# Last batch of a graph layer: which triangle rows TensorE transposes, when, and into which banks

### What does this kernel compute?

```python
# x: (8, 1024, 512), adj: (1024, 1024) of zeros and ones; per batch:
h = maximum(layernorm(x), 0)
z_l, z_g, v = h @ W_lang.T, h @ W_grav.T, h @ W_V.T
zn  = z_l / max(norm(z_l), eps)
A_l = maximum(zn @ zn.T, 0) * not_eye
A_g = exp(-max(sq + sq.T - 2 * z_g @ z_g.T, 0) / (2 * sigma**2)) * not_eye
K_m = (A_m * adj) / max(rowsum(A_m * adj), eps)        # m = l, g
out = x + ((w * K_l + (1 - w) * K_g) @ v) @ W_O.T
```

### What was edited?

In the last batch rows 1 to 4 take the way by planes, with their splits, DMA transposes and merges; rows 5 to 7 are still transposed by TensorE, now into the four ring banks, ahead of products 1, 3 and 5. The products turn over four banks in place of two. Adjacency rows 4 to 7 are loaded at the batch's start into the space of W[0] and W[1]. Five v pieces in place of four come after the off pieces, and TensorE's wait for the low half of the last v now stands ahead of product 0. VectorE masks row s + 4 in step s in place of s + 3.

```diff
@@ -80,15 +80,16 @@
         return k == OFF - 1 or off_pieces[k + 1][1] != off_pieces[k][1]
 
 
+    RAW_FROM = 5
     raw_pieces = []
-    for i in range(1, T):
+    for i in range(RAW_FROM, T):
         for m in (L, G):
             for j in range(0, i, HB):
                 raw_pieces.append((m, i, j, min(HB, i - j)))
     RAW = len(raw_pieces)
     DG = 2 * T // HB
 
-    V_LATE = 4
+    V_LATE = 5
     H_BEHIND = 2
     COLT_AT = {False: 3, True: 2}
 
@@ -112,11 +113,11 @@
 
     def rows_ahead(last):
 
-        return 3 if last else 2
-
-    def late_v(last):
-
-        return {T - V_LATE: L, T - V_LATE + 1: G} if last else {}
+        return 4 if last else 2
+
+    LATE_MASK = {4: (2, L), 5: (2, G), 6: (3, L)}
+    LATE_MERGE = {4: ((L, 3),), 6: ((G, 3),), 7: ((L, 4), (G, 4))}
+    RAWS_BEFORE = {1: ((L, 5), (G, 5)), 3: ((L, 6), (G, 6)), 5: ((L, 7), (G, 7))}
 
     def z_behind(s):
 
@@ -125,7 +126,6 @@
 
     ROW_WRITE = 1
 
-    RAW1_AT = 8
     MASK_AT = {5: (0, L), 7: (0, G), 9: (1, L), 11: (1, G)}
     MERGE_AT = {6: (L, 1), 8: (G, 1), 14: (L, 2), 16: (G, 2)}
     SCALE_AT = {8: 0, 12: 1}
@@ -136,7 +136,7 @@
     AB = 2
     KT_DMA = 2 * 16
 
-    assert HALF == 2 and ZT == 2 * T and T % HB == 0 and RAW1_AT < OFF
+    assert HALF == 2 and ZT == 2 * T and T % HB == 0
     assert (len(order(False)) - T + ZT) % PM == 0 and (KC, T) == (4, 8)
 
     with ExitStack() as ctx:
@@ -150,7 +150,7 @@
         bank = [ctx.enter_context(nc.psum_tensor(f"bank{i}", [P, BANK], F32)) for i in range(8)]
         ring_bank, raw_bank, kv_bank = bank[0:PM], bank[PM:PM + 3], bank[PM + 3]
         colT_bank = kv_bank
-        product_banks = {False: [kv_bank] + raw_bank[::-1], True: [kv_bank, raw_bank[2]]}
+        product_banks = {last: [kv_bank] + raw_bank[::-1] for last in (False, True)}
 
 
         ident = sb("ident", [P, P])
@@ -266,6 +267,14 @@
 
             return (b * T + i) % AB, (b * T + i) // AB + 1
 
+        def adj_row(b, i):
+
+            if b == B - 1 and i >= 2 * AB:
+                held = W[(i - 2 * AB) // 2][:, i % 2, :, :].rearrange("p c d -> p (c d)").bitcast(F32)
+                return held[:, :], adj_cleared, i - 2 * AB + 1
+            n, turn = adj_turn(b, i)
+            return adjm[:, n, :], adj_ready[n], turn
+
         def planes_of(buffer, m, i):
 
             return buffer[:, 2 * m * i * P:2 * (m + 1) * i * P].rearrange("p (w j n) -> p w j n", w=2, j=i)
@@ -324,16 +333,9 @@
                       "h": (lo_ready["h"], 0), "z": (lo_ready["z"], 0)}
 
 
-        RAW4 = min(q for q, piece in enumerate(raw_pieces) if piece[1] == 4)
-
-        def raw_at(q, last):
-
-
-            if last and q >= RAW4:
-                turn = q - RAW4
-                return (ring_bank + raw_bank[0:2])[turn % (PM + 2)], None if turn < PM else RAW4 - 1 if turn < PM + 2 else q - PM - 2
-            n = 2 if last else 3
-            return raw_bank[q % n], q - n if q >= n else None
+        def raw_at(q):
+
+            return ring_bank[q % PM], q - PM if q >= PM else None
 
         def product_bank(i, last):
 
@@ -438,6 +440,8 @@
                 if last:
                     write_row(b)
                     load_rows(b)
+                    for i in range(2 * AB, T):
+                        sp.dma_start(adj_row(b, i)[0], adj[i * P:(i + 1) * P, :]).then_inc(adj_held[i - 2 * AB], 16)
                 if not last:
                     sp.wait_ge(full["diag"], nth(DG, b, 0))
                     for i in range(XL):
@@ -477,24 +481,20 @@
                                            plane[:, 0:4 * i * P]).then_inc(plane_landed, 16)
 
                 for i in range(AB, 2 * AB):
-                    if not last:
-                        transpose_planes(i - 1)
+                    transpose_planes(i - 1)
                     load_adj(b, i)
                 lag = KN if last else 2
                 for s in range(T + lag):
 
                     if s >= lag and last:
                         store(b, s - lag)
-                    if last:
-                        for i in {2: (4, 5), 3: (6,), 4: (7,)}.get(s, ()):
-                            load_adj(b, i)
                     if s < T:
                         transposes(s)
                     if not last and 0 < s < T - 1:
                         load_adj(b, s + 3)
                     if s >= lag and not last:
                         store(b, s - lag)
-                    if not last and s + 3 < T:
+                    if s + 3 < (RAW_FROM if last else T):
                         transpose_planes(s + 3)
                     if s >= lag:
                         next_xr(s - lag)
@@ -555,6 +555,13 @@
             for i in range(AB):
                 clear_diagonal(0, i)
 
+            def clear_held(i):
+
+                pool.wait_ge(adj_held[i - 2 * AB], 16)
+                d = adj_row(B - 1, i)[0][:, i * P:(i + 1) * P]
+                nc.gpsimd.affine_select(out=d, in_=d, compare_op=ALU.not_equal, fill=0.0, base=0,
+                                        pattern=[[-1, P]], channel_multiplier=1).then_inc(adj_cleared, 1)
+
             def split_planes(b, m, i):
 
                 if i > 1:
@@ -575,14 +582,17 @@
                     steps[0] = 0
                     for i in range(T):
                         layernorm(b + 1, i)
-                if not last:
-                    for m in (L, G):
-                        split_planes(b, m, 1)
-                for i in range(AB, T if last else T + AB):
-                    if not last and i < T:
+                if last:
+                    for i in range(2 * AB, T):
+                        clear_held(i)
+                for m in (L, G):
+                    split_planes(b, m, 1)
+                for i in range(AB, RAW_FROM if last else T + AB):
+                    if i < T:
                         for m in (L, G):
                             split_planes(b, m, i)
-                    clear_diagonal(b, i)
+                    if not last or i < 2 * AB:
+                        clear_diagonal(b, i)
 
             for b in range(B - 1):
                 batch(b, False)
@@ -666,15 +676,21 @@
                             exp_row(b, T - 1)
                             high_row(b, last, 1)
                         high("v", b, k, where["v", k][0])
+                        if last and k == T - 2:
+                            scale_language(b, 2)
                         if last and k == T - 1:
-                            scale_language(b, 2)
+                            high_row(b, last, 2)
+                            scale_language(b, 3)
+                        if last:
+                            for m, i in LATE_MERGE.get(k, ()):
+                                merge_planes(b, m, i)
                     if kind == "h":
                         high_h(b, k)
                         if k + 1 < T:
                             make_h(b + 1, k + 1, xl[:, (k + 1) % XL, :])
                     if kind == "off" and ends_row(k):
                         exp_row(b, off_pieces[k][1])
-                    if kind == "off" and k in MERGE_AT and not last:
+                    if kind == "off" and k in MERGE_AT:
                         merge_planes(b, *MERGE_AT[k])
                     if kind == "off" and k in SCALE_AT:
                         scale_language(b, SCALE_AT[k])
@@ -687,8 +703,8 @@
 
                     if s < T and not last:
                         high("z", b + 1, 2 * s, where["z", 2 * s][0])
-                    if s + 2 < T and last:
-                        high_row(b, last, s + 2)
+                    if s + 3 < T and last:
+                        high_row(b, last, s + 3)
                     for k in z_behind(s):
                         if not last:
                             high("z", b + 1, k, where["z", k][0])
@@ -845,12 +861,11 @@
                 if m == L and i > 2:
 
                     dve.wait_ge(k_split, nth(T, b, i - 3))
-                turn = adj_turn(b, i)
+                row, cleared, count = adj_row(b, i)
                 if m == L:
-                    dve.wait_ge(adj_ready[turn[0]], turn[1])
-                row = adjm[:, turn[0], :]
+                    dve.wait_ge(cleared, count)
                 scalar, op = ((0.0, ALU.max), (1.0, ALU.min))[m]
-                if i > 0 and not last:
+                if i > 0 and not (last and i >= RAW_FROM):
                     dve.wait_ge(merged[m], nth(T - 1, b, i - 1))
                     nc.vector.scalar_tensor_tensor(masked(m, i)[:, 0:i * P], masked(m, i)[:, 0:i * P], scalar,
                                                    row[:, 0:i * P], op, ALU.mult, accum_out=part[:, i, m, 0:1])
@@ -858,7 +873,7 @@
                     if (pm, pi) == (m, i) and last:
 
                         dve.wait_ge(raw_full, piece + 1)
-                        nc.vector.scalar_tensor_tensor(masked(m, i)[:, j * P:(j + n) * P], raw_at(piece, last)[0][:, 0:n * P], scalar,
```

(32 more changed lines are left out.)

### Where does the old version spend its time?

The page is one execution under the profiler, slowest core; times in us unless marked ns, Lnnn a source line. Parts: engine busy times, 40 slices in busy tenths (PEclk is TensorE's granted clock), DMA queues, the critical chain, the costliest instruction groups (busy, mean ns, idle before and its releaser), DMA issues.

```text
span 1255.0 us, 19606 instructions
## 1 busy us (share of the span) xinstructions
PE 1240.1 (99%) x7475; PEld 656.1 (52%) x7475; DVE 824.3 (66%) x2009; ACT 528.2 (42%) x769; POOL 276.4 (22%) x585
## 2 busy tenths in 40 slices
PE   7999999999999999999999999999999999999998
PEld 4465544655446554555446454465544655446653
DVE  5456776477754777457864678647876377763785
ACT  4334445244534345343462534524355244531331
POOL 3013231132402223032230313113222132400000
PEclk9999999999999999999999999999999999999999
DMA  6016478364874559653695637845478364971157
GB/s 252 1 34 139 89 182 184 108 151 97 196 177 119 121 111 206 153 145 76 139 205 164 120 82 164 192 133 139 89 171 198 99 144 101 201 180 61 51 114 189
DMA packets 337022, 171.76 MB, mean 137 GB/s; under 512 B 300960, under 2 KB 301088, under 8 KB 335904
## 3 DMA queue, kind: packets, MB, share of 16 engines
q1 hardware_dynamic: 336928, 170.51, 57.8%
HBM read 79.69 MB, written 16.84 MB: 77 GB/s over the span
## 4 chain that ended last, share of the span: by engine, by line
PE 88%; DVE 5%; issue 2%; DMA 2%; ACT 2%; SPq 0%; POOLq 0%; POOL 0%; ACTq 0%; DVEq 0%
PE bank L1011 66%; PE bank L1149 21%; DMA tri<-in_L_gnn_W_lang_dram 1%; DMA planeT<-plane 1%; ACT mask_g L720 1%; DVE mask_g L866 1%; ACT mask_l L720 0%; ACT mask_l L725 0%; PE bank L998 0%; DVE zT L757 0%; DVE mask_l L866 0%; DVE mask_g L855 0%; DMA adjm<-in_adj_dram 0%; DVE mask_l L855 0%; DVE xr L984 0%
## 5 line engine op out<-in xcount | busy, mean ns | idle before, releaser
L1011 PE MATMUL bank<-zT 128*128 128x128 f16 (+3 forms) x3456 | 380.2, 272 | 0.0
L1011 PE MATMUL bank<-hT,W 128*128 128x512 f16 x1536 | 341.6, 379 | 0.0
L1011 PEld LDWEIGHTS bank<-zT 128*128 128x128 f16 x3456 | 258.8, 98 | 123.6 <-DVE tri L916 0.3
L1149 PE MATMUL bank<-v,KT 128*128 128x512 f16 x1152 | 256.2, 379 | 0.3 <-DMA KT<-rows 0.3
L1011 PEld LDWEIGHTS bank<-hT,W 128*128 128x128 f16 x1536 | 150.1, 98 | 178.8 <-issue 0.6
L567 POOL COPY plane<-tri 128x256 uint16<-128x256 uint16 (+3 forms) x182 | 143.3, 823 | 258.6 <-DMA planeT<-plane 216.0
L1149 PEld LDWEIGHTS bank<-v,KT 128*128 128x128 f16 x1152 | 112.6, 98 | 135.8 <-issue 1.1
L725 ACT ACTIVATE mask_l<-mask_l,wr 128x1024 f32<-128x1024 f32 x64 | 73.4, 1147 | 231.3 <-DVE wr L875 231.3
L1011 PE MATMUL bank<-W,hT 128*128 128x512 f16 x768 | 168.4, 379 | 0.0
L757 DVE TENSOR_TENSOR zT<-bank,zT 128x512 f16<-128x512 f32 x128 | 87.3, 686 | 95.1 <-ACT zT L596 95.1
L880 DVE SCALAR_TENSOR_TENSOR mask_l<-mask_g,wr,mask_l 128x1024 f32<-128x1024 f32 x64 | 86.8, 1357 | 52.1 <-ACT mask_l L725 51.4
(11 more groups left out here) (96 smaller groups left out, 999.6 us busy)
## 6 DMA issues: line engine op xcount, KB each, us to landing
adjm<-in_adj_dram SPq DMA_DIRECT2D x64, 512.0 KB, 3.8
xr<-in_x_dram SPq DMA_DIRECT2D x64, 256.0 KB, 3.0
out_dram<-xr SPq DMA_DIRECT2D x64, 256.0 KB, 2.3
KT<-in_x_dram SPq DMA_DIRECT2D x56, 256.0 KB, 4.1
rows<-row_dram SPq DMA_DIRECT2D x8, 1024.0 KB, 5.5
v<-in_x_dram SPq DMA_DIRECT2D x4, 512.0 KB, 9.5
tri<-in_L_gnn_W_O_dram SPq DMA_DIRECT2D x4, 256.0 KB, 3.4
tri<-in_L_gnn_W_V_dram SPq DMA_DIRECT2D x4, 256.0 KB, 4.9
```

Of the source, the lines that this page charges most:

```text
L1011: last = nc.tensor.matmul(dst, lhs(pl), rhs(pr), start=at == 0, stop=at == n - 1)
L1149: last = nc.tensor.matmul(product_bank(i, last_batch)[:, :], KT_of[i % KN][:, pl, j, :], v[:, pr, j, :], start=at == 0, stop=at == T * len ...
```

### How long did it take before?

| what | us |
|---|---|
| median of 3 runs | 1259.3 (1257.1 to 1260.07) |
| the profiled execution | 1256.9 |
| its span in the profile | 1255.0 |
| TensorE busy in the span | 1240.1 (99%) |
| VectorE busy | 824.3 (66%) |
| ScalarE busy | 528.2 (42%) |
| GpSimd busy | 276.4 (22%) |
| TensorE busy from 1170 to 1255 us | 78.6 of 85 |
| VectorE busy from 1170 to 1240 us | 59.1 of 70 |

### What happened to the run time?

The edit cost 1.6% of the run time.

| what | before | after |
|---|---|---|
| median | 1258.86 us (1257.1 to 1260.07, 4 runs) | 1278.62 us (1277.76 to 1279.59, 4 runs) |
| ratio after to before, 95% interval | | 1.016 (1.0148 to 1.0172) |
| the profiled execution | 1256.9 | 1278.01 |
| its span | 1255.0 | 1276.3 |
| start of product 0 | 1203.35 | 1201.36 |

A forecast was written before the change was run, and what follows sets the result against it. TensorE was taken to bound the last batch. Product 7 ending at 1262.0, 10.3 us behind the 1251.7 of before, plus 2 us for VectorE's delay made 1259.3 + 12, about 1271 us, range 1265 to 1277.

The forecast's parts named there:

- two orders collide: Last batch: TensorE's and VectorE's orders put a whole chain of 11.3 us between products 4 and 5.
- its rival: Last batch: additions of products 1 and 2 pass the masks, KT transposes never held, 5.5 us gained, 1254 us; faster 0.03.
- The start of product 0: Last batch on TensorE: product 0 starts near 1201.8, as the transposes ahead of it are gone.
- From the mask of row 7 to the end of the addition behind it: VectorE, last batch: mask, low half, combine and addition take 6.6 us.
- the sum: Last batch: product 0 near 1201.8, product 4 at 1229.9, product 5 at 1246.4, product 7 ends at 1262.0, before 2 us added.
- the 2 us added for VectorE coming late to row 5: Last batch: VectorE reaches row 5 only after rows 3 and 4, which delays product 3 too; 2 us added.

### Why the forecast had the direction right and the size too small

The change makes the kernel 19.8 us slower (1258.86 to 1278.62 us, ratio 1.016, interval 1.0148 to 1.0172). The forecast was 12 us slower, with 1277 us as its upper end.

**The main cause** is that two orders collide. VectorE masks row 7 ahead of the addition of product 2; TensorE transposes the operand of that mask only behind product 4; and SyncE issues the transposes of row 5 only behind the store of product 2. So product 5 could not be prepared before product 4 had ended, and TensorE stood for 10.8 us ahead of it; product 3 was held for 6.0 us by VectorE's order alone, as the addition of product 0, which lets the transposes of row 3 go, came behind two rows' masks and combines, 13 us after product 0 had ended; and product 4 was held for 2.8 us by that order together with the buffer told of below. The kernel with VectorE's additions put ahead of its masks took 1264.9 us, the one with row 7 transposed one product earlier took 1269.7, and with both edits it took 1256.0 us, 0.9971 of the kernel before (0.9959 to 0.9984), with every other part of the change in place. From the start of product 0 to the end of product 7 the three took 54.9, 62.0 and 48.6 us, against 71.7 in the changed kernel and 48.4 in the kernel before. This is what the prediction named, and its rival, that the additions get past the masks and 5.5 us are gained, did not come about: VectorE idled for 12.8 us ahead of that mask, with the addition of product 2 behind it.

**What held.** The start of product 0 was forecast at 1201.8 and was 1201.36, as the transposes ahead of it had gone; that it came so close is in part luck, as in edits of the kernel that leave all ahead of product 0 alone it started anywhere from 1201.40 to 1204.75. From the mask of row 7 to the end of the addition behind it 6.6 us were forecast and 6.64 measured; for row 6 it was 9.3. Products 1 and 2 followed without a wait.

**The step that failed** is the sum behind it: it held the transposes of a row by the addition alone, put nothing for the buffer that the row's high and low halves are written to, and nothing for TensorE's clock behind a wait. From the first transpose of a row on TensorE to the product held behind it, it put 11.3 us: 0.2 to the mask, 6.6 to the end of the addition, 4.5 to the product. Product 7 was forecast to end at 1264.0 (1262.0 and the 2 us added for VectorE coming late to row 5), and VectorE's last addition began on it at 1273.0. The 9.0 us come in three nearly equal parts.

- Product 4 started 3.0 us late (1234.9 for 1229.9 and 2). ScalarE's high half of row 5 goes into the buffer that row 3 used, and waited for the landing of the transposes of row 3 at 1225.5; VectorE idled for 2.8 us behind it, in the middle of the chain from mask to addition that the sum took as 6.6 us without a gap. From the addition to the product it was 5.2 us and not 4.5, and VectorE was 0.4 us less late to row 6 than allowed for.
- Product 5 came 19.4 us after product 4, for 16.5 in the sum. Product 4 took 6.9 us and not 5.2, as TensorE's granted clock was 0.75 in it; the first mask began 0.75 us after the first transpose and not 0.2; and from the addition to the product it was 5.1 us and not 4.5.
- From the start of product 5 to the end it took 18.7 us, for 15.6 in the sum, which took three products in a row. The same buffer held the high half of row 7 until the transposes of row 5 had landed at 1254.2, so those of row 6 went out at 1257.7 and product 6 began 8.2 us after product 5.

The buffer is the largest of these terms. With a third buffer for the high and low halves, and nothing else changed, the stretch of the eight products fell from 71.7 to 66.1 us and the time from 1278.6 to 1274.7. Of these 5.6 us 4.0 were gained by the start of product 5, the wait ahead of product 4 and part of the lowered clock behind it, and 1.6 behind it. The other 3.4 of the 9.0 us stayed: 1.4 of them are product 5, which still took 6.6 us at a clock of 0.78; the rest, read from the trace and not tested by a run, is spread over the lowered clock in products 3 and 4 (12.2 us for the two in place of 10.4), the start of the mask and the transposes.

The range was too narrow for the same reason: its upper end allowed 6 us for terms left out. The wait for the buffer stands in the trace of the kernel before, as idle time of ScalarE ahead of the high halves of rows 5 and 6:

```profile
1223.98 1.06 ACT L711 ACTIVATE rows<-mask_l 128x1024 f16<-128x1024 f32 x1 [3.17 <-DMA KT<-rows]
...
1229.51 1.06 ACT L711 ACTIVATE kn<-mask_l 128x1024 f16<-128x1024 f32 x1 [2.14 <-DMA KT<-kn]
```

It cost nothing there, as VectorE had a mask to do meanwhile and came to the two low halves at 1226.11 and 1232.65 without a gap. In the changed kernel the transposes go out later, so the same wait is 7.06 us ahead of the high half of row 5, and VectorE stands behind it.

**A cost that looks larger than it is.** Products 3, 4 and 5 took 6.5, 6.9 and 7.5 us in place of 5.2, with a mean granted clock of 0.80, 0.75 and 0.69, between the two levels of 2.4 and 1.2 GHz. This row is of the view of stretches for product 5 in the changed kernel (length, busy time of the engines, granted clock, share of the DMA engines, GB/s):

```profile
1254.28:1261.80 7.52, 7.52 (x24) 2.75 (x24) 2.55 (x3) 1.01 (x1) 0.00 (x0) 0.69 0.54 127
```

That is 5.3 us more of matmul time. But with the idle time filled with other matmuls, the clock 1.00 and each of the three 5.2 us, the kernel took 1278.36 us. Product 6 waited 2.3 us longer, for a transpose that does not wait for the end of product 5. With product 3 it is the same: product 4 did not start earlier. Only the 1.7 us of product 4 stood on the path, because the transposes of row 7 follow it on TensorE; product 5 did start 1.4 us earlier, and that was given back in products 6 and 7, which took 12.2 us at 0.86 for 10.4 at 1.00. The Trainium skill ("TensorE: Matmul & The Clock Gate", Part 1: The HAM clock gate) has it that the gate knows two states, 1.2 and 2.4 GHz, and that activity is what releases the throttle. The run with the filled waits agrees: 1.00 in products 3 to 5 once TensorE was not idle ahead of them, and 0.86 in products 6 and 7, behind the one wait of 2.86 us that was left idle.

### What carries over to other kernels?

When a step of one engine is moved, list for each engine, in its own order, what stands ahead of the instruction that sends the next piece of work out, here a store and its semaphore ahead of a transpose, and check that none of it needs something that another engine does later. Keep what frees a buffer or opens a gate, like the addition of a finished product, ahead of what may wait for work that has not yet been issued. And when such a chain is summed, add each buffer's turn as a wait of its own, also where the profile before shows it only as idle time that costs nothing: such a hold comes out as soon as the pieces arrive late.

### What did the runs show of the hardware?

The low clock was granted in the products behind a wait, and did not always show in the wait itself: in the changed kernel it was 1.00 over the 2.9 us ahead of product 4 and 0.75 in the product, and the 14 transposes right behind that product ran at 1.00. These are the rows of the view of stretches for the wait, the product and the transposes:

```profile
1232.02:1234.90 2.88, 0.14 (x1) 0.02 (x1) 0.00 (x0) 0.04 (x1) 0.00 (x0) 1.00 0.92 181
1234.90:1241.77 6.87, 6.86 (x24) 2.79 (x25) 0.00 (x0) 1.01 (x1) 0.00 (x0) 0.75 0.06 23
1241.77:1243.40 1.63, 1.63 (x15) 1.45 (x13) 0.88 (x3) 0.00 (x0) 0.00 (x0) 1.00 0.00 0
```

The first 32 us of the kernel, which no edit touched, differed by up to 3.4 us between profiled executions: with the additions first, 20 to 40 us ran at a clock of 0.91, where the changed kernel had 1.00, and product 0 began at 1204.75 and not at 1201.36. Why was not looked into. It is as large as what the kernel with both orders mended gains on the kernel before (1259.48 to 1256.03 us), so where the last batch was judged, it was judged from the start of product 0.
